# Row maxima of attention scores: two heads in one VectorE instruction, and another split of the PSUM banks

**Profiler page.** How to read it: one execution, slowest core, us unless ns; L and a number is a source line. 1 busy time by engine, 2 the same in 40 slices (tenths; PEclk the granted TensorE clock), 3 DMA queues, 4 the chain that set the end, 5 groups by cost and what they waited for, 6 DMA issues and landing times. The chain is left out here.

```text
span 641.3 us, 10070 instructions; the slowest of 8 cores (635.7 to 641.3 us)
## 1 busy us (share of the span) xinstructions
PE 531.4 (83%) x2972; PEld 396.0 (62%) x2972; DVE 309.2 (48%) x739; ACT 230.9 (36%) x436; POOL 112.5 (18%) x129
## 2 busy tenths in 40 slices
PE   2999975999999956999986565799985995999972
PEld 1456644999999955899975444355534994445431
DVE  4366504334334345677316362887704323788514
ACT  1445541222222213655312030636661220656740
POOL 5270004313254021000001102450001003400002
PEclk9999985899999986999996777969995997999985
DMA  6000004121243002000004100400000000000000
GB/s 181 4 3 2 1 2 117 31 70 43 74 107 99 2 3 52 1 1 3 2 0 110 44 0 14 121 0 2 2 0 1 1 1 0 2 1 2 2 1 17
DMA packets 21989, 17.85 MB, mean 28 GB/s; under 512 B 5521, under 2 KB 18208, under 8 KB 21938
## 3 DMA queue, kind: packets, MB, share of 16 engines
q1 hardware_dynamic: 21074, 16.43, 9.6%
q10 hardware_dynamic: 864, 0.79, 0.5%
HBM read 16.94 MB, written 0.26 MB: 27 GB/s over the span
## 5 line engine op out<-in xcount | busy, mean ns | idle before, releaser
L866 DVE TENSOR_REDUCE A_negmax<-A_psR 128x1 fp32r<-128x512 f32 (+3 forms) x192 | 110.7, 618 | 32.6 <-PE A_psR L694 18.1
L588 ACT ACTIVATE A_PT<-A_psC 128x512 f32<-128x512 f32 (+3 forms) x192 | 96.8, 543 | 71.4 <-PE A_psC L720 45.2
L691 PE MATMUL A_psR<-g_Kone,A_Qop 128*128 128x512 f32 (+3 forms) x192 | 82.2, 448 | 7.4 <-DVE A_negmax L866 4.3
L720 PE MATMUL A_psC<-A_Qop,g_Kone 128*128 128x512 f32 (+3 forms) x192 | 74.0, 409 | 0.4 <-DVE A_Qop L872 0.3
L1191 PEld LDWEIGHTS M_psY<-gated_weights_M_W,M_act 128*128 128x128 f32 x288 | 69.7, 325 | 1.3
L1191 PE MATMUL M_psY<-gated_weights_M_W,M_act 128*128 128x128 f32 x288 | 68.4, 382 | 0.0
L691 PEld LDWEIGHTS A_psR<-g_Kone,A_Qop 128*128 128x128 f32 x192 | 37.5, 198 | 40.2 <-issue 37.5
L1343 DVE SCALAR_TENSOR_TENSOR M_act<-M_psa,gated_weights_M_b,M_gate 128x512 f32<-128x512 f32 x36 | 27.0, 750 | 72.5 <-ACT M_gate L1139 72.5
L737 PE MATMUL A_psO<-A_PT,A_VA 128*32 128x256 f32 (+3 forms) x768 | 55.6, 364 | 2.7 <-ACT A_Osb L575 1.5
L1139 ACT ACTIVATE M_gate<-M_psg,gated_weights_M_b 128x512 f32<-128x512 f32 x36 | 24.7, 687 | 90.5 <-PE M_psg L160 89.5
L720 PEld LDWEIGHTS A_psC<-A_Qop,g_Kone 128*128 128x128 f32 x192 | 35.8, 195 | 11.0 <-issue 8.8
(11 more groups left out here) (414 smaller groups left out, 954.8 us busy)
## 6 DMA issues: line engine op xcount, KB each, us to landing
gated_weights_M_raw<-L_ffn_We SPq DMA_DIRECT2D x12, 384.0 KB, 3.6
gated_weights_M_W<-L_ffn_We SPq DMA_DIRECT2D x12, 192.0 KB, 4.2
A_raw_weights<-L_ffn_w SPq DMA_DIRECT2D x2, 512.0 KB, 7.8
experts_weights_M_W<-L_ffn_w SPq DMA_DIRECT2D x8, 128.0 KB, 5.2
M_raw_weights<-L_attn_Wq SPq DMA_DIRECT2D x1, 512.0 KB, 6.1
M_raw_weights<-L_attn_Wk SPq DMA_DIRECT2D x1, 512.0 KB, 7.1
M_raw_weights<-L_attn_Wv SPq DMA_DIRECT2D x1, 512.0 KB, 3.6
eed_forward_weights_L_Wo<-L_attn_Wo SPq DMA_DIRECT2D x1, 512.0 KB, 4.6
```

Source lines behind the costliest of these rows:

```text
L588: act.activation(PT[k % 2][:, hh, 0:N], psC[n % BANKS][:, 0:N], ACT.Exp).then_inc(exped, 1)
L691: mm = pe.matmul(out[:, 0:N], Qop[g][:, tokens(u)], Kone[g][:, hh, 0:N], start=True, stop=not causal, skip_group_check=True)
L720: mm = pe.matmul(out[:, 0:N], Kone[g][:, hh, tokens(u)], Qop[g][:, lo:T], start=True, stop=not causal, skip_group_check=True)
L866: dve.tensor_reduce(negmax[g % 2][:, u, BLOCK * hh:BLOCK * hh + 1], psR[n % BANKS][:, 0:N], AX.X, ALU.max, negate=True).then_inc(maxed, 1)
```

**Old kernel.**

- median of 3 runs: 643.34 us (642.68 to 646.6)
- span of the profiled execution on its slowest core (no time of its own beside the span is given): 641.3 us
- spans of the 8 cores: 635.7 to 641.3 us, granted clock 0.888 to 0.896
- busy over the span: TensorE, VectorE, ScalarE: 531.4, 309.2, 230.9 us
- row maxima (line 866), 192 instructions: 110.7 us busy, 32.6 us idle ahead of them
- exponentials (line 588), 192 instructions: 96.8 us busy, 71.4 us idle ahead of them
- row scores (line 691), 192 matmuls: 82.2 us busy, 7.4 us idle ahead of them
- A0, 20 to 80 us: TensorE, VectorE, ScalarE busy: 58.20, 33.64, 29.78 us of 60
- A2, 414 to 440 us: the same: 23.48, 22.23, 10.89 us of 26, granted clock 0.80
- A2, 440 to 468 us: the same: 27.94, 18.57, 19.15 us of 28, granted clock 1.00

**Task.**

```python
def attention(x):                       # A0, A2 and A3, cut to what they share
    Q, K, V = split_heads(...), split_heads(...), split_heads(...)     # [16 heads, 512, 8]
    scores = einsum('hid,hjd->hij', Q, K) / sqrt(8)
    # A0: causal, less the distance i - j (ALiBi-like decay)
    # A2: keys and values are inputs of their own, Q, K and V pass a ReLU
    # A3: Q and V have a low-rank correction
    attn = softmax(scores, axis=-1)
    out = einsum('hij,hjd->hid', attn, V)
    return out (@ Wo + bo in A0 and A3)

x = layernorm(x + attention(x))
```

**Patch.** The four banks of row scores become two tiles of two banks each, and the column scores keep two banks instead of three. Row scores of heads n and n + 1 (n even) go to the two halves of a tile, and one `tensor_reduce` over 128 x 2 x N writes both columns of maxima. It waits for the second of the two matmuls; the matmuls of a pair wait, at the even one, for the reduction two pairs before. The counter of maxima counts pairs. `BANKS` also shortens the ring of the projections from five banks to four.

```diff
--- before.py
+++ after.py
@@ -456,7 +456,7 @@
 
 
     NB = 2 * NG
-    BANKS = 3
+    BANKS = 2
     HEADS, UNITS = NG * NT * GH, NG * NT
 
     LEAD = NT * GH + GH
@@ -478,7 +478,8 @@
         if not crossed:
             oT = m.sb("oT", [P, T])
         rden = m.sb("rden", [P, NT, GH, 1])
-        psR, psC = ([m.ps(f"ps{n}{i}", [P, T]) for i in range(BANKS)] for n in "RC")
+        psR = [m.ps(f"psR{i}", [P, 2, T]) for i in range(2)]
+        psC = [m.ps(f"psC{i}", [P, T]) for i in range(BANKS)]
         psO, psT = m.ps("psO", [P, T]), m.ps("psT", [P, T])
         filled, xs_ready, x_turned, xT_ready, x_kept = \
             (m.sem(n) for n in ("filled", "xs_ready", "x_turned", "xT_ready", "x_kept"))
@@ -667,7 +668,7 @@
                 def values():
                     src = wts.vT if crossed else xT
                     for t in range(NT):
-                        mm = pe.matmul(psR[0][:, tokens(t)], src[:, tokens(t)], wts.Wv[:], start=True, stop=True)
+                        mm = pe.matmul(psR[0][:, 0, tokens(t)], src[:, tokens(t)], wts.Wv[:], start=True, stop=True)
                     mm.then_inc(v_made, 1)
 
                 def rows(n):
@@ -684,10 +685,10 @@
                     if n == 0:
 
                         pe.wait_ge(v_ready, 1)
-                    elif n >= BANKS:
-
-                        pe.wait_ge(maxed, n - BANKS + 1)
-                    out = psR[n % BANKS]
+                    elif n >= 4 and n % 2 == 0:
+
+                        pe.wait_ge(maxed, n // 2 - 1)
+                    out = psR[n // 2 % 2][:, n % 2, :]
                     mm = pe.matmul(out[:, 0:N], Qop[g][:, tokens(u)], Kone[g][:, hh, 0:N],
                                    start=True, stop=not causal, skip_group_check=True)
                     if causal:
@@ -697,7 +698,7 @@
 
                 def turn_max(g):
 
-                    pe.wait_ge(maxed, NT * GH * (g + 1))
+                    pe.wait_ge(maxed, NT * GH // 2 * (g + 1))
                     if g > 1:
 
                         pe.wait_ge(out_scaled, g - 1)
@@ -846,7 +847,7 @@
                 dve.wait_ge(filled, 1)
                 heads = lambda v: v.rearrange("p t (h d) -> p t h d", d=HD)
                 bias = wts.bv[:].rearrange("p (h d) -> p h d", d=HD).unsqueeze(1).broadcast_to([P, NT, H, HD])
-                made = dve.tensor_tensor(VA[:, :, :, 0:HD], psR[0][:].rearrange("p (t h d) -> p t h d", t=NT, d=HD),
+                made = dve.tensor_tensor(VA[:, :, :, 0:HD], psR[0][:, 0, :].rearrange("p (t h d) -> p t h d", t=NT, d=HD),
                                          bias, ALU.add)
                 made.then_inc(v_ready, 1)
                 if crossed:
@@ -855,7 +856,10 @@
                     dve.tensor_scalar(VA[:, :, :, 0:HD], VA[:, :, :, 0:HD], 0.0, None, ALU.max).then_inc(v_ready, 1)
 
                 def maximum(n):
-                    k, hh = divmod(n, GH)
+
+                    if n % 2 == 0:
+                        return
+                    k, hh = divmod(n - 1, GH)
                     g, u = divmod(k, NT)
                     N = (u + 1) * P if causal else T
 
@@ -863,8 +867,8 @@
                     if u == 0 and hh == 0 and g >= 2:
 
                         dve.wait_ge(max_turned, g - 1)
-                    dve.tensor_reduce(negmax[g % 2][:, u, BLOCK * hh:BLOCK * hh + 1], psR[n % BANKS][:, 0:N], AX.X,
-                                      ALU.max, negate=True).then_inc(maxed, 1)
+                    dve.tensor_reduce(negmax[g % 2][:, u, BLOCK * hh:BLOCK * (hh + 1) + 1:BLOCK],
+                                      psR[n // 2 % 2][:, :, 0:N], AX.X, ALU.max, negate=True).then_inc(maxed, 1)
 
                 def take_max(g):
 
```

**Outcome.** The kernel now needs 1.3% more time.

The changed kernel takes 652.62 us (median of 4 runs, 651.13 to 657.51), the kernel before beside it 644.64 us: a ratio of 1.013, 95% interval 1.0084 to 1.0177. It is 8 us slower, and above the range given. The span of the profiled execution's slowest core is 651.4 us, its time 652.74 us.

What follows compares the result with a forecast made beforehand. TensorE was taken to set the pace in the middles, VectorE only in the lead. The sum was 643.3 + 0.3 (leads) + 2.2 (tails) = 645.8 us, range 642.0 to 651.0, within 1% at 0.80.

Steps and rivals of the forecast that it cites:

- The middle of the stages: A0, A2, A3: TensorE sets the pace (A3, 580 to 607 us: busy 27.00, VectorE 18.41), so shorter maxima give nothing back.
- The lead: Before the first column scores, VectorE sets the pace; 0 to +0.3 us forecast in A2 and in A3 together.
- the saving set against it: Lead: a pair needs 1,125 ns instead of 1,214 for two single reductions, saving 0.8 us over nine pairs.
- The tails: After the row scores, two column banks wait 0.17 us in half or all of ten pairs: 0.9 to 1.7 us each in A2, A3.
- The price of the instruction: VectorE's row maxima: one reduction over 2x512 was to take about 1,201 ns.
- The way to a slower end that was named: A2, A3: two-bank reduction takes 2.0 us instead of 1.2, 64 pairs lose 0.3 each: 663 us; slower by over 1%: 0.14.

**Why the prediction was wrong: the lead's waits took TensorE's clock.**

The prediction put the time at 645.8 us, within 1%; the kernel takes 652.62 us, 1.3% more than before. Its largest term was missing. Each stage is told in four stretches: the lead, from the first row score until VectorE begins to add the first maxima to the queries; the handover, from there to the first column score; the middle, to the last row score; the tail, to the last column score. In A0, A2 and A3 together they grew by 9.3 us.

The middle of the stages was to be untouched, since TensorE is full there and VectorE has time to spare. This step failed. TensorE stays full, but not at its full clock: just before, it waits longer for VectorE, its granted clock falls from 2.4 to 1.2 GHz, and the first microseconds of the middle run at half speed (in A3 80 matmuls in 14 us at a mean clock of 0.82 on one core, 88 at 1.00 on another of the same execution). The stretch from which the step was read, 580 to 607 us of A3, begins 15 us behind the first column score, and there it holds: from the ninth column score to the last row score A2 and A3 take 30.7 us before and after. The middles grow ahead of that, by 2.0, 1.3 and 1.7 us in A0, A2 and A3. With matmuls of no use put into TensorE's waits, the handover still waiting on VectorE and the column banks still two, the clock was at 2.4 GHz through the three middles, they came back by 4.7 us in sum, and the kernel took 647.94 us, 4.7 less. Some 0.4 of that A2 had lost before the change too, its clock being low at the start of the middle already then. So the main cause of the slower kernel is the clock, with some 4.3 of the 9.3 us in the middles alone; the other 0.7 us of the middles stay when the clock is full. With single reductions on the same banks, which leave TensorE less idle in A3 (2.02 us from the first row score to the first column score, against 3.48), the kernel took 646.4 us.

In A3 the clock fell on six of eight cores within the second of two waits, of 0.66 and 1.33 us, around the first turned maxima, and on none when the same places idled for 0.19 and 0.42. The Trainium skill, "TensorE: Matmul & The Clock Gate", Part 1, says that "the default state is throttled, and activity releases the throttle": the trace agrees, as the clock was low where TensorE had idled more.

The lead was to lose at most 0.3 us in A2 and A3 together. The mechanism was right, the size was not: lead and handover together grew by 0.6 us in A2 and 0.8 in A3. The one row score that VectorE used to reduce while TensorE turned the first maxima is now half of a later pair, and the row score that opens the column scores waits 1.33 us for its bank instead of 0.79, 0.5 us more where 0.6 us of work had been named. But the saving set against it did not arrive. Four pairs back to back take 4.70 us, 1.175 each, not the 1.125 forecast from nine single ones at 607 ns, so a pair saves 0.04 us and not 0.09; and the chain begins only behind the second matmul. From the first row score to the start of the first addition A3 takes 12.63 us against 12.60: the saving is used up. The handovers grew by 0.5 us in A2 and 0.8 in A3, of which some 0.25 in A3 is the fallen clock (2.28 us where it was full).

The tails were right: 0.9 to 1.7 us were forecast in each of A2 and A3 for two column banks, and 0.95 and 1.04 were measured, 0.46 in A0. The tails are as long with single reductions (15.0 us), so this is not the pair's price. When the last 16 column scores were given four banks, the last 14 of A3 took 8.65 us, as before, against 9.27: 0.6 us of the 1.04 are shown to be the banks'. The other 0.4 fall ahead of them, where the banks were still two, and were not tried by themselves.

The price of the instruction was right: 1,201 ns forecast, 1,223 measured. The way to a slower end that was named, a reduction over two banks that streams worse, did not happen: from the ninth column score of A2 and A3 on, the pace is that of before. (For it VectorE's spare 8.6 us were spread over some 16 pairs; of its 32 instructions in that stretch 26 are row maxima, so it was 13 pairs.) The kernel became slower by another way.

Of the 0.7 us of the middles that are not clock, 0.6 are A0's. They are there with single reductions too (36.98 us, against 36.38 before), and the trace puts them at the first five column scores, where TensorE waits for exponentials to free the two column banks; a price of these banks in a middle had not been forecast. What stays open is when the clock falls. In A3 it fell in the runs with the most idle time of TensorE, but with the same waits two of eight cores kept it; in A0 it fell on all eight, and had fallen on three before the change.

**What to carry to other kernels.**

Merging small instructions into one on an engine that isn't the bottleneck makes its results, and the banks it frees, come in larger lumps; look at which engine waits for the lump. If that is TensorE, look at the start of the stretch behind the wait, not at its middle, and price the wait twice: the wait itself, and what the matmuls behind it cost at 1.2 GHz. Before the saving is counted, compare the merged instruction with the back-to-back pace of the small ones, not with their single durations, and give each bank taken away a price at the place where its ring is tightest, here a tail without other work.

**What the runs showed of the hardware.**

Idle time in pieces, none longer than 1.33 us, came before TensorE's clock halved. With 2.8 to 3.5 us of it in all (medians of the cores), from A3's first row score to its first column score, the clock fell on 22 of 24 cores (three executions), and with 1.6 to 2.4 us on none of 24. No single wait decides it: behind the same waits one of 1.32 us left the clock full on all eight cores of one kernel, and on two of eight of another the clock fell within it. Cores of one execution with the same waits differ (6 of 8 fell), so one change of this kind gives cores of two speeds: from its first row score to its last column score A3 took 66.6 us on the two that kept the clock and 68.4 on the others. And work of no use in TensorE's waits made the changed kernel 4.7 us faster.
